# Row copies ahead of gate functions on ScalarE, and shares made in five pieces

## The diff under test

ScalarE's order inside a unit: the copies of turned rows now all stand ahead of the gate functions. VectorE's 15 small operations for the shares, made at once at the start of unit 8 before, are made in five parts in units 2 to 6.

```diff
@@ ScalarE
             def unit(n):
                 if n == TAIL_UNIT:
                     gate_exponentials(NG - 1)
+                turned, raised = turned_in(n), raised_in(n)
                 if n == BEFORE - 1:
                     take_sums(n)
-                    for j, slot in enumerate(turned_in(n)):
-                        if j == 2:
-                            silu(n + 1)
-                        high_rows(slot)
-                    silu(n + 2)
-                else:
-                    for one in raised_in(n):
-                        silu(one)
-                    for slot in turned_in(n):
-                        high_rows(slot)
-                for one in raised_in(n):
+                for slot in turned:
+                    high_rows(slot)
+                for one in raised:
+                    silu(one)
+                for one in raised:
                     high(one)
                 if n != BEFORE - 1:
                     take_sums(n)
@@ VectorE
-            def shares():
+            def shares(part):
...
+                if part == 0:
+                    dve.reciprocal(top1[:, :], top1[:, :])
+                    then(dve.reciprocal(top2[:, :], top2[:, :]))
+                    then(dve.tensor_tensor(share[:, :], top1[:, :], top2[:, :], ALU.add))
+                if part == 1:
+                    then(dve.reciprocal(share[:, :], share[:, :]))
+                    then(dve.tensor_scalar(share[:, :], share[:, :], gate3[:, 0:1], None, ALU.mult))
+                    then(dve.tensor_tensor(top1[:, :], top1[:, :], share[:, :], ALU.mult))
+                if part == 2:
+                    dve.tensor_tensor(lower_first[:, :], first_pick[:, :], rank[:, :], ALU.is_gt)
+                    then(dve.tensor_tensor(lower_second[:, :], rank[:, :], first_pick[:, :], ALU.is_gt))
+                    then(dve.tensor_tensor(top2[:, :], top2[:, :], share[:, :], ALU.mult))
+                if part == 3:
...
+                if part == 4:
...
@@ VectorE, unit(n)
-                if n == BEFORE:
-                    shares()
+                if TAIL_UNIT + 2 <= n < TAIL_UNIT + 7:
+                    shares(n - TAIL_UNIT - 2)
```

More of the change, by code:

```diff
@@ new lines, in shares @@
+            def shares(part):
[12 more added lines that the diff above has]
+                if part == 3:
+                    dve.tensor_tensor(share_tmp[:, 0, :], top1[:, :], lower_first[:, :], ALU.mult)
+                    dve.tensor_tensor(share_tmp[:, 1, :], top2[:, :], lower_second[:, :], ALU.mult)
+                    dve.tensor_tensor(share_tmp[:, 2, :], top1[:, :], lower_second[:, :], ALU.mult)
+                    then(dve.tensor_tensor(share_tmp[:, 3, :], top2[:, :], lower_first[:, :], ALU.mult))
+                if part == 4:
+                    dve.tensor_tensor(top1[:, :], share_tmp[:, 0, :], share_tmp[:, 1, :], ALU.add)
+                    dve.tensor_tensor(top2[:, :], share_tmp[:, 2, :], share_tmp[:, 3, :], ALU.add).then_inc(shares_ready, 1)
```

## The computation

```python
x = x + tanh(g_xattn) * cross_attention(ctx, layernorm(x))       # 64 x 64 tokens, 128 wide, 16 heads
xf = layernorm(x)                                                # 4096 tokens x 128
gates = sigmoid(xf @ Wg)                                         # 8 experts
vals, idx = top_k(gates, 2)
vals = vals / vals.sum(-1)                                       # the shares
shared = silu(xf @ Ws1) * (xf @ Ws3) @ Ws2                       # 128 -> 256 -> 128
routed = sum over the 2 chosen experts of share * (silu(xf @ We1) * (xf @ We3) @ We2)
x = x + tanh(g_ffn) * (shared + routed) / 3
```

## The kernel as it stood

| | |
|---|---|
| time, median of 3 (lowest to highest) | 433.19 us (432.39 to 433.51) |
| the profiled execution: its time / its span | 436.38 us / 434.5 us |
| PE busy | 339.9 us, 78% |
| DVE busy | 333.8 us, 77% |
| ACT busy | 251.0 us, 58% |
| POOL busy | 264.0 us, 61% |
| chain that ended last | PE 47%, DVE 23%, issue 12%, ACT 10%, POOL 4%, DMA 2% |
| `token_sums` stores, L736 | 78 of about 0.99 us |

### Profiler output for the unedited kernel

The page is one execution under the profiler, slowest core; times in us unless marked ns, Lnnn a source line. Parts: engine busy times, 40 slices in busy tenths (PEclk is TensorE's granted clock), DMA queues, the critical chain, the costliest instruction groups (busy, mean ns, idle before and its releaser), DMA issues.

```text
span 434.5 us, 10794 instructions
## 1 busy us (share of the span) xinstructions
PE 339.9 (78%) x3756; PEld 260.2 (60%) x3756; DVE 333.8 (77%) x862; ACT 251.0 (58%) x592; POOL 264.0 (61%) x372
## 2 busy tenths in 40 slices
PE   0689999998899897999747699867899999887000
PEld 0356667766577664867635488766677776876000
DVE  2469999999999999999964966676566677776057
ACT  1267788887677764678544356535466655554080
POOL 4275667665378987698678776005537777677600
PEclk9999999999899988899986989989999999999655
DMA  3940599992011111000001171443267665671296
GB/s 90 286 109 3 209 396 391 396 394 79 14 27 52 44 33 49 15 26 27 27 27 49 52 265 51 148 132 102 72 213 243 238 216 183 230 239 48 78 363 194
DMA packets 40468, 63.13 MB, mean 145 GB/s; under 512 B 5888, under 2 KB 25216, under 8 KB 40416
## 3 DMA queue, kind: packets, MB, share of 16 engines
q1 hardware_dynamic: 34288, 52.81, 35.4%
q0 software_dynamic: 4544, 9.38, 6.5%
q10 hardware_dynamic: 1584, 0.27, 0.3%
HBM read 17.39 MB, written 30.11 MB: 109 GB/s over the span
## 4 chain that ended last, share of the span: by engine, by line
PE 47%; DVE 23%; issue 12%; ACT 10%; POOL 4%; DMA 2%; DVEq 0%; POOLq 0%; ACTq 0%; SPq 0%
PE ps L1374 6%; PE ps L1376 5%; PE ps L1375 5%; PE ps L1315 5%; PE ps L1269 3%; DVE row_max L1088 3%; PE ps L1414 3%; PE ps L1304 2%; ACT c_sb L902 2%; PE ps L1334 2%; PE ps L1325 2%; DVE inv_sum L1129 2%; PE ps L1400 2%; PE ps L1402 2%; DVE x_sb L1222 2%
## 5 line engine op out<-in xcount | busy, mean ns | idle before, releaser
L656 POOL DMA_INDIRECT expert_rows<-c_sb,pos x64 | 64.7, 1011 | 17.0 <-issue 17.0
L736 POOL DMA_INDIRECT token_sums<-prob,y_at x40 | 39.8, 996 | 41.1 <-DVE prob L1192 31.7
L856 ACT ACTIVATE h_hi<-prob 128x512 fp32r<-128x512 f32 x55 | 34.2, 631 | 40.9 <-DVE prob L1152 39.7
L698 POOL TENSOR_TENSOR k_mask<-k_st,head_mask 128x512 f32<-128x512 f32 x32 | 33.5, 1047 | 32.2 <-ACT k_st L812 31.9
L736 POOL DMA_INDIRECT token_sums<-probT,y_at x38 | 37.7, 992 | 23.0 <-DVE probT L1192 13.9
L849 ACT ACTIVATE probT<-ps 128x512 f32<-128x512 f32 x55 | 32.8, 598 | 32.2 <-PE ps L1376 27.6
L1269 PE MATMUL ps<-k_mask,qT 32*64 32x256 f32 x512 | 45.1, 423 | 7.3 <-DVE prob L1094 6.4
L1088 DVE TENSOR_REDUCE row_max<-ps 128x16 f32<-128x1024 f32 x32 | 39.0, 1219 | 8.6 <-PE ps L1269 8.4
L1158 DVE TENSOR_TENSOR h_lo<-prob,h_hi 128x512 fp32r<-128x512 f32 x55 | 36.7, 690 | 9.9 <-ACT h_hi L856 7.0
L1152 DVE TENSOR_TENSOR prob<-ps,probT 128x512 f32<-128x512 f32 x55 | 36.4, 684 | 8.9 <-ACT probT L849 6.5
L820 ACT ACTIVATE probT<-ps 128x512 f32<-128x512 f32 x64 | 35.2, 595 | 9.8 <-PE ps L1315 9.7
(11 more groups left out here) (203 smaller groups left out, 1000.6 us busy)
## 6 DMA issues: line engine op xcount, KB each, us to landing
expert_rows<-zeros SPq DMA_DIRECT2D x35, 520.0 KB, 5.3
wbuf_hi<-w_hi SPq DMA_DIRECT2D x12, 384.0 KB, 2.7
wbuf_lo<-w_lo SPq DMA_DIRECT2D x12, 384.0 KB, 3.1
c_sb<-expert_rows SPq DMA_DIRECT2D x12, 260.0 KB, 2.8
w_raw<-in_L_ffn_We_dram SPq DMA_DIRECT2D x24, 128.0 KB, 4.6
xT_hi<-w_hi SPq DMA_DIRECT2D x7, 384.0 KB, 3.3
xT_lo<-w_lo SPq DMA_DIRECT2D x7, 384.0 KB, 4.1
c_sb<-token_sums SPq DMA_DIRECT2D x8, 256.0 KB, 4.2
```

The source lines that it names most:

```text
L656: pool.indirect_dma_start(out=xs, out_offset=bass.IndirectOffsetOnAxis(pos[:, k, i:i + 1], 0), in_=c_sb[:, i, :], in_offset=None).then_inc ...
L736: pool.indirect_dma_start(out=ys, out_offset=bass.IndirectOffsetOnAxis(y_at[:, s, k:k + 1], 0), in_=yrows(s)[:, k * D:(k + 1) * D], in_off ...
L856: act.activation(h_hi[:, q % 4, :], h[:, q % 2, :], ACT.Copy).then_inc(h_hi_done, 1)
```

## Forecast, written ahead of the run

TensorE was taken as the limit most of the time, GpSimd's stores as next. Shares 2.8 + 1 us, row waits 7.5 us and some 2 us of smaller waits made 13 us: 433.2 to 420.0 us, range 416.0 to 426.0.

## Measured

The edit saved 3.3% of the run time.

| | before | after |
|---|---|---|
| time, median (lowest to highest) | 433.06 us (432.39 to 433.51) | 418.82 us (418.41 to 422.69) |
| ratio of the times | | 0.9666, 95% interval 0.9619 to 0.9713 |
| the profiled execution: its time / its span | 436.38 / 434.5 us | 418.41 / 416.7 us |
| PE / DVE / ACT / POOL busy | 339.9 / 333.8 / 251.0 / 264.0 us | 331.6 / 330.9 / 250.1 / 263.5 us |

What follows compares the result with a forecast made beforehand.

Steps and rivals of the forecast that it cites:

- TensorE is the limit and waits to turn rows: Slot stage: TensorE busy 19.09 of 20 us of full slots; its row turnings waited 12.0 us in 20 places for VectorE.
- The shares, 2.8 us of wait and 1 us of clock, at almost no cost in the shared units: Near unit 8: moving the shares saves a 2.8 us TensorE wait and about 1 us of lowered clock, costing almost nothing.
- 7.5 us of row waits and 2 us of smaller ones: Slots: 7.5 of 9.2 us of row waits go, plus some 2 us on the same signal and at slot-width changeover.
- VectorE nearly full in the half slots, where it keeps a part: Half slots: VectorE's copy-multiply-copy-subtract loop is nearly full, so part of the 9.2 us of row waits stays; 7.5 us taken.
- the sum: Whole kernel: shares 2.8 + 1 us, row waits 7.5 us of 9.2, smaller waits some 2 us; 13 us in all.
- GpSimd would hold back 1 us or less: End of slots: four stores take about 5.2 us, like a full slot; idle time in half slots limits loss to 1 us.
- The way to the other side, ScalarE late with the gate functions: Units: ScalarE delays gate functions 0.3 us over 27 slots, ending at 435 us; slower by over 0.3% was given 0.02.

## Review

### Why the prediction was right in its time, and where two of its terms were wrong

The main cause of the gain is that the low half of the next slot's rows is made early. ScalarE's copy of these rows no longer stands behind a gate function that waits for the whole raising product, so VectorE makes the low half while TensorE is still raising, and its release, which frees PSUM bank 7 and makes the rows ready to be raised, no longer holds TensorE. TensorE's wait for it fell from 12.0 to 1.6 us. A full slot went from 5.66 us on average to 5.03 us, a half slot from 3.42 to 2.80 us. In the full slots of the kernel before, TensorE's turning started 0.15 us after this release, and in the changed kernel 2.5 us after it. The new order alone, with the shares left where they were, took 422.84 us, where the kernel before took 433.06 us. With the order kept but the low half put back behind VectorE's product, so that the release comes late, the kernel took 431.46 us. Whether the free bank or the ready low half counts for more was not separated, as one signal stands for both. The share operations were the second, separate part.

**TensorE is the limit and waits to turn rows.** Right for the full slots, where it was busy 19.09 of 20 us before and 20.00 of 20 us after.

**The shares, 2.8 us of wait and 1 us of clock, at almost no cost in the shared units.** Right in size. With the shares alone moved, TensorE took 121.9 us from the first turned slot to the last product, where it had taken 125.7 us: 3.8 us less. The granted clock around unit 8 rose from 0.84 to 1.00. The five parts cost about 0.4 us: in the 11 us ahead of the first turned slot TensorE was busy 10.41 us, and 10.77 us before.

**7.5 us of row waits and 2 us of smaller ones.** Wrong in size. The order alone took 14.3 us off that stretch, not 9.5. The step that failed is adding up the waits that the profile shows in front of TensorE's turning. Over nine steps of the full slots these were 2.1 us in all, but the nine steps became 50.9 - 45.2 = 5.7 us shorter. The starts show where the rest lay. From the last turning of sums to the turning of rows it was 337.09 - 336.27 = 0.82 us before and 328.60 - 328.16 = 0.44 us after, a difference of 0.38 us of which 0.23 us was shown as a wait, since the ends of pipelined products are modelled. From there to the first raising product it was 332.00 - 331.40 = 0.60 us before and 323.93 - 323.57 = 0.36 us after: behind a turning that had to wait, the product too started later.

**VectorE nearly full in the half slots, where it keeps a part.** Right in kind. VectorE's timeline of two half slots in the changed kernel:

```profile
284.97 0.15 DVE L1169 SCALAR_TENSOR_TENSOR second<-c_sb 128x2 f32<-128x2 f32 x1
285.04 0.42 DVE L1176 TENSOR_TENSOR xT_lo<-ps,xT_hi 128x256 fp32r<-128x256 f32 x1
285.37 0.15 DVE L1178 SCALAR_TENSOR_TENSOR y_at<-second,nowhere 128x2 int32<-128x2 f32 x1
285.44 0.69 DVE L1152 TENSOR_TENSOR prob<-ps,probT 128x512 f32<-128x512 f32 x1
286.83 0.69 DVE L1158 TENSOR_TENSOR h_lo<-prob,h_hi 128x512 fp32r<-128x512 f32 x1 [0.70 <-ACT h_hi L856]
287.44 0.42 DVE L1192 COPY prob<-ps 128x256 f32<-128x256 f32 x1
287.78 0.15 DVE L1169 SCALAR_TENSOR_TENSOR second<-c_sb 128x2 f32<-128x2 f32 x1
```

The durations of one round and its 0.70 us wait add up to 0.15 + 0.42 + 0.15 + 0.69 + 0.70 + 0.69 + 0.42 = 3.22 us; the round itself, 284.97 to 287.78 us, is 2.81 us, because each operation starts before the one ahead has ended (0.33 us behind an operation of 0.42 us, 0.61 us behind one of 0.69 us). The Trainium skill, "VectorE: DVE Perf Modes", section "The DRAIN you can't avoid", says that a next operation that is not held starts before the pipeline of the one ahead is empty; where no wait lies between two operations, this trace agrees.

This round of 2.81 us is also the length of a half slot, 2.80 us, and TensorE still waits for VectorE in it, though the profile shows no wait. TensorE's turning of sums and of rows in the changed kernel:

```profile
285.26 0.38 PE L1425 MATMUL ps<-ident,k_mask 128*128 128x128 f32 x2
285.67 0.41 PE L1414 MATMUL ps<-ident,c_sb 128*128 128x128 f32 x2
```

and with the new order alone, in a slot where VectorE's release lay 1.15 us back:

```profile
287.34 0.38 PE L1420 MATMUL ps<-ident,k_mask 128*128 128x128 f32 x2
287.55 0.38 PE L1409 MATMUL ps<-ident,c_sb 128*128 128x128 f32 x2
```

In the changed kernel the rows are turned 0.41 us behind the sums and 0.15 us after the release, as in the kernel before; in the other slot 0.21 us behind the sums. So VectorE keeps about 0.2 us per half slot, an estimate from these two gaps. With seven such turnings between 279.75 and 370.25 us that is about 1.4 us, near the 1.7 us that the sum had left to it (9.2 - 7.5).

**GpSimd would hold back 1 us or less.** Wrong in size. Four stores at 1.26 us are 5.04 us, a full slot is 5.03 us: GpSimd stored without a wait for sums from 310.5 us on and never caught up. The last store began 9.9 us behind the last product before and 13.7 us behind it after, so the change gave 3.8 us back there. That the stores hold it is shown by leaving half of them out: then the last store comes 3.1 us behind the last product and the kernel takes 411.83 us. With 12 of the 78 left out of the kernel before, the ratio to it was 0.9983 (0.9934 to 1.0033), no change that could be told; in the changed kernel 12 fewer brought the ratio from 0.9666 to 0.9583, with intervals that overlap.

**Luck.** The errors of these two terms have opposite signs. TensorE's slot stage became 18.2 us shorter, 3.8 us were given back to the stores, and the first turned slot came 67.3 us behind the last score product, 1.1 us later than before. Of the 1.1 us, 0.4 us are the parts of the shares. The other 0.7 us lie in a stretch whose granted clock was 0.69 (237 to 248 us), against 0.84 in the same stretch before (241.7 to 252.7 us); with the new order alone, which changes no instruction up to there, it was 0.72, so the change does not explain it; what does was not tried. 18.2 - 3.8 - 1.1 = 13.3 us is near the 13 us of the sum, which came out by luck.

**The way to the other side, ScalarE late with the gate functions.** It did not happen in steady slots. ScalarE waited for turned rows 4 times, 6.3 us in all, not in each of 27 slots; TensorE turns rows first in its unit, so the copy comes ahead of the raising product that a gate function waits for. The price had also been added up wrongly: 0.3 us in 27 slots is 8.1 us, which would have taken the forecast of 420 us to 428 us and not to 435 us.

### What to carry to other kernels

On an engine that runs in order, put work whose input is already there ahead of work that waits for a long product, above all when it releases something that the limiting engine wants; and make sure that every engine on the way to that release does the same, since one late step (the low half behind a product) gave the whole gain back (431.46 us). Take the size of a wait from start to start and not only from the idle time that the profile shows: an engine that starts 0.15 us behind a release, every time, is still waiting for it. Before sizing such a gain, lay the new period beside each other engine's load per period, also from start to start and not by summed durations: here the next limit (5.04 us of stores for a 5.03 us slot) was read rightly, but called harmless because it had gaps in the old schedule.

### What the runs showed of the hardware that had not been expected

Indirect stores of 128 rows by 128 floats left GpSimd mostly every 1.26 us (0.96 us and 0.30 us of issue), 64 of them in 82 us, and TensorE's pace did not feel it: its slot stage took 107.5 us with 78, 66 and 39 stores alike. VectorE's operations in a half slot began 0.07 to 0.09 us before the end of the one ahead where no wait lay between them. And one and the same attention stage ended at 204.0 to 204.9 us in some executions and 208.6 us in others, with a granted clock from 150 to 200 us of 0.93 to 0.97 in the first and 0.90 in the second. The 4.7 us between the two compared traces are a third of the gain that was measured here, so the traces could only be compared from a mark behind it.
